# A graph layer and a routed mixture of experts: edge loads split by partitions, the router's table made in steps, whole comparisons in one sort

## What was changed

Edge arrays of 127 full rows are loaded as 112 rows, 15 rows and the rest. In the router the attention vectors are multiplied into the weights ahead of the projection, which gets 8 more columns; the splitting and the store follow each step, the store on GpSimd. In the second list's sort each comparison is one instruction in place of four. In the block after the router, the fourth expert's weights are loaded after the first store of results, and the first indices are made before any weights are waited for.

```diff
@@ load_edges @@
-    eng.dma_start(tile[0:full, :], array[0:full * s.cols].rearrange("(p c) -> p c", p=full)).then_inc(sem, 16)
+    even = full - full % 16
+    for r in ((0, even), (even, full)):
+        eng.dma_start(tile[r[0]:r[1], :], array[r[0] * s.cols:r[1] * s.cols].rearrange("(p c) -> p c", c=s.cols)
+                      ).then_inc(sem, 16)
...
@@ sort_grains @@
+            at.pieces = PIECES if at.s is gnn else 1
...
-                    for c in range(0, BLOCK_EDGES, BLOCK_EDGES // PIECES):
-                        part = slice(c, c + BLOCK_EDGES // PIECES)
+                    for c in range(0, BLOCK_EDGES, BLOCK_EDGES // at.pieces):
+                        part = slice(c, c + BLOCK_EDGES // at.pieces)
                         ts(match[0:B, slot % 2, part], keys[0:B, slot % 2, part], pidx[0:B, 0:1], None, ALU.is_equal
                            ).then_inc(matched, 1)
...
-                    for c in range(0, HALF, HALF // PIECES):
-                        part = slice(c, c + HALF // PIECES)
-                        last = tt(one_lane[:, k % 2, part], digit[:].unsqueeze(1).to_broadcast([P, HALF // PIECES, P, 2]),
+                    for c in range(0, HALF, HALF // at.pieces):
+                        part = slice(c, c + HALF // at.pieces)
+                        last = tt(one_lane[:, k % 2, part], digit[:].unsqueeze(1).to_broadcast([P, HALF // at.pieces, P, 2]),
...
@@ router_table @@
-            sp.wait_ge(table_ready, 3)
-            sp.dma_start(tab_d[0:NP, :].rearrange("(t p) f -> p t f", p=P), own[:]).then_inc(table_out, 16)
-            sp.wait_ge(blanked, 4)
-            sp.dma_start(tab_d[NP:NP + 1, :], blank[:]).then_inc(table_out, 16)
-            sp.wait_ge(table_out, 32)
+        @block.gpsimd
+        def _(pool):
+            pool.wait_ge(blanked, 4)
+            pool.dma_start(tab_d[NP:NP + 1, :], blank[:]).then_inc(table_out, 16)
+            for step in range(steps):
+                pool.wait_ge(table_ready, 2 + SPLITS * (step + 1))
+                pool.dma_start(node_rows(tab_d, step), own[:, step * TG:(step + 1) * TG, :]).then_inc(table_out, 16)
+            pool.wait_ge(table_out, 16 * (steps + 1))
...
+            dve.wait_ge(weights_in, 48)
+            for k in range(2):
+                chain.step(dve.tensor_tensor(prod[:, k], wg[:, :, 0:HE], att[:, k].unsqueeze(1).to_broadcast([P, 2, HE]),
+                                             ALU.mult))
+                dve.tensor_reduce(wg[:, :, HE + k * HEADS:HE + (k + 1) * HEADS],
+                                  prod[:, k].rearrange("p t (h e) -> p t h e", h=HEADS), AX.X, ALU.add
+                                  ).then_inc(table_ready, 1)
...
             def take_h(step):
                 dve.wait_ge(h_ready, step + 1)
-                dve.tensor_copy(own[:, bass.ds(step * TG, TG), 0:HE], h_ps[:]).then_inc(h_taken, 1)
+                tiles = bass.ds(step * TG, TG)
+                dve.tensor_copy(own[:, tiles, 0:TAB], h_ps[:, :, 0:TAB])
+                dve.tensor_copy(nodes["asd"][:, tiles, :], h_ps[:, :, TAB:WIDE]).then_inc(h_taken, 1)
+                dve.wait_ge(h_taken, step + 1)
+                dve.nop(nofuse=True)
+                parts = own[:, tiles, TAB:TABW].bitcast(BF16)
+                whole = own[:, tiles, HE:TAB]
+                for k in range(PARTS):
+                    dve.tensor_copy(parts[:, :, k * HEADS:(k + 1) * HEADS], whole).then_inc(table_ready, 1)
+                    if k < PARTS - 1:
+                        dve.wait_ge(table_ready, 2 + SPLITS * step + 2 * k + 1)
+                        dve.tensor_tensor(left[:], whole, parts[:, :, k * HEADS:(k + 1) * HEADS], ALU.subtract
+                                          ).then_inc(table_ready, 1)
+                        dve.wait_ge(table_ready, 2 + SPLITS * step + 2 * k + 2)
+                        whole = left[:]
...
-            dve.wait_ge(weights_in, 48)
-            for k, target in ((0, own[:, :, HE:TAB]), (1, nodes["asd"][:])):
-                chain.step(dve.tensor_tensor(prod[:], own[:, :, 0:HE],
-                                             att[:, k].unsqueeze(1).to_broadcast([P, NT, HE]), ALU.mult))
-                dve.tensor_reduce(target, prod[:, :, :].rearrange("p t (h e) -> p t h e", h=HEADS), AX.X,
-                                  ALU.add).then_inc(table_ready, 1)
-                dve.wait_ge(table_ready, k + 1)
-            split(dve, chain, own[:, :, TAB:TABW].bitcast(BF16), own[:, :, HE:TAB], left[:])
-            dve.sem_inc(table_ready, 1)
...
@@ greatest_scores @@
             first_experts.load(nc, sp, *weights)
-            last_expert.load(nc, sp, *weights)
...
+            store(0)
+            last_expert.load(nc, sp, *weights)
+            with sp.Fori(1, STEPS // 2) as i:
+                store(i)
...
             act.wait_ge(numbered, 1)
-            first_experts.loaded(act)
-            last_expert.loaded(act)
-            experts.load(act, 0, 0)
...
             for k in range(AHEAD):
                 fields(k, k, 0)
+            experts.load(act, 0, 0)
+            first_experts.loaded(act)
```

More of the change, by code:

```diff
@@ L273, in load_edges @@
     assert full == P - 1
-    eng.dma_start(tile[0:full, :], array[0:full * s.cols].rearrange("(p c) -> p c", p=full)).then_inc(sem, 16)
+    even = full - full % 16
+    for r in ((0, even), (even, full)):
+        eng.dma_start(tile[r[0]:r[1], :], array[r[0] * s.cols:r[1] * s.cols].rearrange("(p c) -> p c", c=s.cols)
+                      ).then_inc(sem, 16)
     rest = s.edges - full * s.cols
     eng.dma_start(tile[full:P, 0:rest], array[full * s.cols:s.edges].rearrange("(p c) -> p c", p=1)).then_inc(sem, 16)
-    return 32
+    return 48
 def layernorm_stats(dve, chain, tiles, stats, mv, k0=0):
@@ L423, in _ @@
                 dve.memset(weight[:], 0.0).then_inc(filled, 1)
-            per = 16 if s.edges == s.cols * P else 32
+            per = 16 if s.edges == s.cols * P else 48
             dve.wait_ge(loaded, per * s.words)
@@ L755, in sort_grains, with matches @@
         block = ctx.enter_context(nc.Block())
+        def matches(step):
+            if isinstance(step, int) and step <= gat.blocks:
+                return step
+            return PIECES * step - (PIECES - 1) * gat.blocks
         for at in starts:
+            at.pieces = PIECES if at.s is gnn else 1
             at.rounds, at.lag = (at.s.blocks // 4 - 1, 2) if at.s is gnn else (at.s.blocks // 4, 2)
@@ L805, in body @@
                     if at.due(step):
-                        wait(sp, matched, PIECES * (step - 1))
+                        wait(sp, matched, matches(step - 1) if at.s is gnn else step - 1)
                         sp.dma_start(keys[0:B, slot % 2],
@@ L892, in body @@
                         if g < GROUPS:
-                            pe.wait_ge(matched, PIECES * step + g * PIECES // GROUPS + 1)
+                            pe.wait_ge(matched, (matches(step) if s is gnn else step) + g * at_.pieces // GROUPS + 1)
                             wait(pe, ordered, GROUPS * step + g - 3)
@@ L1058, in body @@
                        ALU.is_equal).then_inc(coded, 1)
-                    for c in range(0, HALF, HALF // PIECES):
-                        part = slice(c, c + HALF // PIECES)
-                        last = tt(one_lane[:, k % 2, part], digit[:].unsqueeze(1).to_broadcast([P, HALF // PIECES, P, 2]),
+                    for c in range(0, HALF, HALF // at.pieces):
+                        part = slice(c, c + HALF // at.pieces)
+                        last = tt(one_lane[:, k % 2, part], digit[:].unsqueeze(1).to_broadcast([P, HALF // at.pieces, P, 2]),
                                   lane[:].rearrange("p (a b) -> p a b", b=2)[:, part].unsqueeze(2)
-                                  .to_broadcast([P, HALF // PIECES, P, 2]), ALU.is_equal)
+                                  .to_broadcast([P, HALF // at.pieces, P, 2]), ALU.is_equal)
                     last.then_inc(coded, 1)
@@ L1192, in router_table @@
         ut = sb("ut", [P, 2, TG, 2, P], F32)
-        wg = sb("wg", [P, 2, HE], F32)
+        WIDE = HE + 2 * HEADS
+        SPLITS = 2 * PARTS - 1
+        wg = sb("wg", [P, 2, WIDE], F32)
         att = sb("att", [P, 2, HE], F32)
@@ L1199, in router_table @@
         scale = sb("scale", [P, TG], F32)
-        prod = sb("prod", [P, NT, HE], F32)
-        left = sb("left", [P, NT, HEADS], F32)
+        prod = sb("prod", [P, 2, 2, HE], F32)
+        left = sb("left", [P, TG, HEADS], F32)
         blank = sb("blank", [1, TABW], F32)
         turned = ctx.enter_context(nc.psum_tensor("rt_turned", [P, 16, P], F32))
-        h_ps = ctx.enter_context(nc.psum_tensor("rt_h", [P, TG, HE], F32))
+        h_ps = ctx.enter_context(nc.psum_tensor("rt_h", [P, TG, WIDE], F32))
         weights_in = sem("weights_in")
@@ L1217, in _ @@
         def _(sp):
-            sp.dma_start(wg[:], W_gat.rearrange("(k p) n -> p k n", p=P)).then_inc(weights_in, 16)
```

(24 more changed lines are left out.)

## The computation

```python
def _L0_gnn_ref(x, row, col, values, out_norm, in_norm):
    xs = out_norm * x
    msg = xs[col] * values[:, None]
    agg = segment_sum(msg, row, num_segments=12500)
    return in_norm * agg

def _forward(x, edge_index, W_gat, att_src, att_dst, b_gat, ln_gamma, ln_beta, W1, b1, W2, b2):
    ...
    h = (x_flat @ W_gat).reshape(M, HEADS, NUM_EXPERTS)          # 4 heads of 4
    src, dst = concatenate([edge_index[0], loops]), concatenate([edge_index[1], loops])
    a_src, a_dst = (h * att_src).sum(-1), (h * att_dst).sum(-1)
    e = leaky_relu(a_src[src] + a_dst[dst], negative_slope=0.2)
    ee = exp(e - segment_max(e, dst)[dst])
    alpha = ee / (segment_sum(ee, dst)[dst] + 1e-16)
    agg = segment_sum(h[src] * alpha[:, :, None], dst).reshape(M, 16) + b_gat
    scores = _layernorm(agg, ln_gamma, ln_beta).reshape(M, HEADS, NUM_EXPERTS).mean(1)
    topk_s, topk_i = top_k(scores, 2)
    w = softmax(topk_s)
    for ei in range(NUM_EXPERTS):
        g = where(topk_i == ei, w, 0.0).sum(-1)
        out = out + g[..., None] * (gelu(x @ W1[ei] + b1[ei]) @ W2[ei] + b2[ei])
    return out

deg_isqrt = maximum(segment_sum(ones, dst), 1.0) ** (-0.5)
x = x + _L0_gnn_ref(_layernorm(x), src, dst, edge_weight, deg_isqrt[:, None], deg_isqrt[:, None])
x = x + _forward(_layernorm(x)[None], ...)[0]
```

## Where the time went without the edit

| what | before |
|---|---|
| median of 3 runs | 7319.21 us (7316.36 to 7325.84) |
| profiled execution, its own time | 7343.4 us |
| span of its trace | 7341.6 us |
| TensorE busy | 5243.0 us (71%) |
| VectorE busy | 4629.0 us (63%) |
| GpSimd busy | 4238.4 us (58%) |
| ScalarE busy | 1465.6 us (20%) |
| mean DMA rate | 78 GB/s |

### Profiler output for the unedited kernel

One profiled execution on the slowest core, in us unless ns is written; L12 is line 12 of the kernel. 1 busy time (PEld: TensorE's weight loads), 2 busy tenths in 40 slices (PEclk: granted clock), 3 DMA queues, 4 the chain that ended last, 5 costly groups with the idle time before them and its releaser, 6 DMA issues. The chain is left out here.

```text
span 7341.6 us, 120864 instructions
## 1 busy us (share of the span) xinstructions
PE 5243.0 (71%) x33053; PEld 3843.4 (52%) x33222; DVE 4629.0 (63%) x11648; ACT 1465.6 (20%) x3347; POOL 4238.4 (58%) x5199
## 2 busy tenths in 40 slices
PE   1888869895555555555555457999999999799930
PEld 1777757773444444444444354555555555477730
DVE  2599979995555555555555465565555555577777
ACT  0022224441000000000000012222222222266620
POOL 0045547776777777777777406665555555366630
PEclk9977768886777777777777658999998999899965
DMA  1011113332333333333334882121111114611138
GB/s 46 22 40 43 43 52 115 106 99 77 104 104 104 104 104 104 104 104 104 104 104 98 82 202 61 34 42 32 37 37 32 32 37 37 30 42 42 39 111 321
DMA packets 357322, 575.88 MB, mean 78 GB/s; under 512 B 100363, under 2 KB 260784, under 8 KB 348397
## 3 DMA queue, kind: packets, MB, share of 16 engines
q0 software_dynamic: 153520, 269.47, 18.6%
q1 hardware_dynamic: 138294, 250.49, 10.4%
q10 hardware_dynamic: 65154, 51.35, 2.2%
HBM read 458.15 MB, written 112.87 MB: 78 GB/s over the span
## 5 line engine op out<-in xcount | busy, mean ns | idle before, releaser
L1123 POOL DMA_INDIRECT ns_got<-xs_d,ns_index x1880 | 1796.3, 955 | 602.7 <-issue 546.8
L1146 PE MATMUL ns_part<-ns_got,ns_spread 128*128 128x256 f32 x3760 | 1373.9, 544 | 1058.0 <-DMA ns_got<-xs_d,ns_index 1013.6
L1146 PEld LDWEIGHTS ns_part<-ns_got,ns_spread 128*128 128x128 f32 x3760 | 1048.7, 286 | 1382.9 <-issue 1128.0
L1428 POOL DMA_INDIRECT am_got<-tab_d,am_index x1192 | 1134.2, 952 | 1044.4 <-ACT am_index L1443 710.7
L1168 DVE TENSOR_TENSOR agg<-agg,ns_part 128x256 f32 x1880 | 792.6, 422 | 1111.3 <-PE ns_part L1146 998.9
L1553 DVE TENSOR_REDUCE am_most<-am_spread 128x4 f32<-128x512 f32 x1192 | 805.4, 690 | 810.8 <-PE am_spread L1489 690.1
L1929 PE MATMUL ex_h_ps<-ex_ut,ex_w 128*128 128x256 f32 x2368 | 751.7, 446 | 0.0
L1949 PE MATMUL ex_y_ps<-ex_w,ex_hid 128*128 128x256 f32 x2368 | 678.0, 410 | 0.6 <-ACT ex_hid L1940 0.6
L829 POOL DMA_INDIRECT rec_gnn<-g_grains,g_index x468 | 521.4, 1114 | 201.1 <-issue 141.5
L829 POOL DMA_INDIRECT rec_gat<-g_grains,g_index x288 | 334.3, 1161 | 375.5 <-ACT g_grains L855 296.8
L1929 PEld LDWEIGHTS ex_h_ps<-ex_ut,ex_w 128*128 128x128 f32 x2368 | 448.6, 210 | 193.2 <-issue 149.6
(11 more groups left out here) (331 smaller groups left out, 7581.1 us busy)
## 6 DMA issues: line engine op xcount, KB each, us to landing
co_y<-y_d SPq DMA_DIRECT2D x14, 3584.0 KB, 14.1
g_keys<-bucket_gnn SPq DMA_DIRECT2D x52, 792.0 KB
y_d<-ex_y SPq DMA_DIRECT2D x49, 768.0 KB, 4.2
ns_got<-xs_d,ns_index POOLq DMA_INDIRECT x1880, 2.8
g_keys<-bucket_gat SPq DMA_DIRECT2D x32, 792.0 KB
am_got<-tab_d,am_index POOLq DMA_INDIRECT x1192
x_d<-rt_x ACTq DMA_DIRECT2D x14, 896.0 KB, 6.0
ut_d<-rt_ut ACTq DMA_DIRECT2D x28, 448.0 KB, 3.9
```

The lines of the kernel that those rows point to most:

```text
L1123: pool.indirect_dma_start(got[:, slot, g], None, xs_d, bass.IndirectOffsetOnAxis(ap=index[:, slot, g:g + 1], axis=0)).then_inc(gathered[sl ...
L1146: pe.matmul(part[:, g, 0:D], spread[:, slot % 2, g], got[:, slot, g], start=True, stop=True).then_inc(multiplied, 1)
L1428: pool.indirect_dma_start(got[:, slot, g, 0:TABW], None, tab_d, bass.IndirectOffsetOnAxis(ap=index[:, slot, g:g + 1], axis=0)).then_inc(ga ...
```

## A guess before measuring

Three touched stretches stand between barriers, so savings there were taken to reach the end. Minus 72 (loads), minus 27 plus 14 (router), minus 10 (indices), minus 10 (comparisons): minus 105, so 7214 us, range 7170 to 7260.

## Timing with the edit

New time over old: 0.9852, so faster.

The changed kernel takes 7221.57 us (median of 4 runs, 7202.10 to 7232.84), the kernel before 7320.28 us on the same chip (4 runs, with the three of the table above among them). The ratio of the runs is 0.9852, with 0.9833 to 0.9872 as its interval: some 108 us less, between 94 and 122. The profiled execution of after took 7227.11 us. That of before, 7343.4 us, lies 23 us over its median, so a difference between the two traces is no measure of the whole; it is read stretch by stretch.

What follows compares the result with a forecast made beforehand.

Steps and rivals of the forecast that it cites:

- the first term: Start, first list's edge arrays: 90 us of slow arrival become 15 to 25 with the split loads; minus 72.
- The router: Router: stepwise store leaves some 15 us at the end instead of 41.7, minus 27; added operations and meeting transfers, plus 14.
- The earlier indices: Stage after the router: with indices made earlier, eight gathers at 1.25 us lie beside VectorE's preparation; minus 10.
- Whole comparisons in the second list's sort: One large lane comparison saves some 0.3 us in 32 blocks, minus 10; match saving goes mostly into the tally wait.
- The strongest way for the time to end on the other side: Narrow stores hold up each router step 3 us or more, 112-partition loads stay at 27 GB/s: about 7340 us; slower 0.02.

## Looking back

### Why the prediction was right

Forecast were 7214 us, 105 less, in four terms; the runs gave about 108 less (94 to 122), and 7221.57 us. The main cause is the first term: the edge loads no longer crawl, and the sort starts 87 us earlier.

- **The edge loads** (forecast: 90 us of slow arrival become 15 to 25, minus 72) are the main cause. VectorE's wait for the first list's edges went from 100.0 to 12.5 us, and the sort starts at 211.7 us instead of 298.9: minus 87. With this part alone the kernel took 7223.91 us against 7311.31, minus 90 (ratio 0.9877, 0.9854 to 0.9901); with all but this part 7278.66, minus 31. The step was right, that 112 rows go at the rate of the 128-row arrays; its size was 15 us too small, at both ends. The slow arrival was read off the slices at 25 to 27 GB/s, some 90 us, but the last array went on arriving behind that, beside the clearing of the records, and the wait was 100.0. And the 15 rows were charged at the slow rate, 11 us for the three arrays, but the whole wait is now 12.5 us, during which the transfers go at 186 to 431 GB/s from the first arrival on. If one engine had carried all 45 of those rows and its 21 rows of the larger loads, it would have needed some 16.5 us (an estimate, at the 0.25 us that a row took before), so the 15 rows were spread as well. The slow rate doesn't come with every number of rows that is no multiple of 16: 127 rows kept one of 16 engines busy (share 0.06, 27 GB/s, 1.0 packet under way on average), while 126 rows made VectorE wait 13.3 us, with 14.1 packets of the edges under way. The Trainium skill, DMA: Bandwidth & Descriptors, section "Why a DMA increments its semaphore by 16 and not by 1", has the rule: the greatest number up to 16 that divides both sides' slowest dimension. The traces agree for 127 (one engine) and 126 (14); by it 15 rows use 15 engines, which no trace here shows by itself.

- **The router** (forecast: the store made step by step takes 27 us off its end, the added operations put 14 into its steps, minus 13). The net came out, in part by luck: the stage took 197 to 204 us with the old form in three traces and 185 to 190 with the new in four, minus 12 in the mean, but both halves were forecast too small, by 5 and 6 us, and the two errors cancel. From the last copy to the next stage there are 7.2 to 7.5 us instead of 38 to 42, since the last store is issued 1.9 us behind the copy and one fourteenth of the table is all that remains. The steps together take 178 to 183 us instead of 159 to 162: in each, 2.0 us of small operations that wait for one another stand where one copy of 0.28 us stood, and little of that falls into idle time.

- **The earlier indices** (minus 10): the first gather starts 1.9 us after the stage's start instead of 19.5, and the first maxima are merged 40.1 us after it instead of 53.0, as VectorE's own preparation now ends last. Minus 13 there. What the stage does behind that, 1889 to 1912 us up to its last maxima in all traces, differs by more between like kernels than this term, so that the 13 us reach the stage's end is not shown.

- **Whole comparisons in the second list's sort** (forecast: the lane comparison's saving of 10 us reaches the end, the match comparison's goes into a wait) were mis-sized: the loop became 4.4 us shorter (2 to 4 by the other traces), and the stage 2 at most. The lane comparison saved 7.8 us over 32 blocks, not 10 (2279 ns for one large one against four times 689, which overlap by some 60 ns each). The match comparison saved 11.6 us, and the prediction rightly kept that out of the sum: VectorE waits behind it for the matmuls of the tally, a count of the first list's edges that runs in the same loop, and that wait went from 50.9 to 66.0 us. It took 15.1 of the 19.4 us, more than the match saved. So the step that failed within this term is that the wait takes the match's saving alone: it took about half of the lanes' as well. With most of the tally's degree products left out, whole comparisons made the loop 11.0 us shorter, and the remaining 8 us appeared in what was left of that wait (4.3 to 12.3 us), at a granted TensorE clock (a mean over stretches at 2.4 and 1.2 GHz) of 0.56 instead of 0.61. Why the wait grew by 3.5 us more than the match shrank with the full tally isn't settled; there the clock was 0.71 in the loop against 0.72, which is too little to say.

By these readings the four terms are 87, 12, 13 and at most 4 us, some 115 in all, within the 94 to 122 measured. That the forecast sum of 105 came so near the measured 108 is in part luck: the loads were priced 15 us too low, and the comparisons 6 to 8 too high. The last three terms were measured only together, as 31 us (20 to 41); what each is worth alone was read from its stretch of the traces.

The strongest way for the time to end on the other side, that narrow stores hold up each router step by 3 us and the 112-row loads stay slow, did not come: a router step grew by some 1.4 us (20 us in 14; between two neighbouring copies, 11.88 against 10.16 us), and the loads were fast.

### What to carry to other kernels

When a load crawls, read the busy share of the DMA engines beside its rate: 0.06 with nothing else under way is one engine of 16, and a few rows split off can bring the others in (here 87 us for a few lines of code). A stretch ahead of a barrier in which every engine waits is worth all of its time; a faster operation on the busiest engine is worth only what the next wait behind it leaves, so look at the engine's next idle row ahead of counting it. Work moved from a stage's end into its steps pays if what disappears at the end (here 32 us) is more than the steps grow (20 us): price both.

### What the runs showed of the hardware

A slow transfer held up the engine that issues it. Before the change, three of the issues of the first list's arrays took SyncE's queue 14.3, 32.0 and 31.5 us (the second number of a row of the timeline), where the split loads took 0.2 to 0.5 us each:

```profile
8.94 14.31 SPq L274 DMA_DIRECT2D gnn_other<-in_dst_dram  x1
23.30 31.98 SPq L276 DMA_DIRECT2D gnn_other<-in_dst_dram  x1
...
55.83 31.47 SPq L276 DMA_DIRECT2D gnn_weight<-in_edge_weight_dram  x1
```

The clearing of the records behind them was issued at 87.35 us instead of 11.54.

GpSimd's instructions that issue the writes of the second list's records took longer beside whole comparisons on VectorE: 1303 to 1306 ns each in three kernels, against 1161 and 1168 in the two with four parts. With the tally cut they took 1401 and 1319 ns, so the form of the comparisons is not all there is to it; no run shows the cause.

The packets of the table's store of 1.3 MB took far less time in sum from GpSimd's queue, in 14 parts, than from SyncE's in one. Queue rows of the DMA view (packets, MB, share of 16 engines' span) of the kernel before, 4378 to 4410 us, where that store is nearly all there is:

```profile
q1 hardware_dynamic: 12562, 1.30, 117.2%
```

and of the changed kernel's router, 4124 to 4312 us, with the row of its 14 stores (KB each, median us to landing):

```profile
q0 software_dynamic: 704, 1.31, 4.3%
...
tab_d<-own POOLq DMA_DIRECT2D x14, 91.0 KB, 4.2
```

12,562 packets and 117.2% of 32 us became 704 packets and 4.3% of 188 us (8.1 us of 16 engines). A share above 100% means that packets of one engine overlap in time, so the first figure is no pure working time. The rows of the table are as narrow as before, 104 bytes; 1.31 MB in 704 packets are some 1860 bytes, or 18 rows, to a packet. The Trainium skill, DMA: Bandwidth & Descriptors, section "SWDGE vs HWDGE vs iDMA", says that a packet of GpSimd's queue may hold up to 64 descriptors; the row count agrees. Whether the packing makes the difference, or the cut into 14 stores, isn't shown: no run has the same stores from SyncE's queue.
